# Causal attention pipelined by half a group instead of a whole one, with paired row maxima and single-head exponentials

**Trace summary.** The page is one execution under the profiler, slowest core; times in us unless marked ns, Lnnn a source line. Parts: engine busy times, 40 slices in busy tenths (PEclk is TensorE's granted clock), DMA queues, the critical chain, the costliest instruction groups (busy, mean ns, idle before and its releaser), DMA issues. The chain is left out here.

```text
span 3267.9 us, 42926 instructions
## 1 busy us (share of the span) xinstructions
PE 2563.5 (78%) x12543; PEld 1378.2 (42%) x12543; DVE 1938.9 (59%) x4351; ACT 1305.9 (40%) x2332; POOL 48.7 (1%) x69
## 2 busy tenths in 40 slices
PE   3188459995989758999999999995368787758796
PEld 1133236663557422334334333323235554445564
DVE  6859944444122448888878877824834469972323
ACT  2134323332331440566656656672135554412212
POOL 0000000000000002000000000000000000000000
PEclk7599779997999875899999999997689998969989
DMA  2100010000000132010111011001000000000000
GB/s 82 55 0 0 0 39 14 13 13 13 1 0 1 39 117 77 11 31 21 31 31 30 22 31 38 4 2 34 0 1 1 1 1 1 1 30 0 26 0 26
DMA packets 70599, 68.16 MB, mean 21 GB/s; under 512 B 12689, under 2 KB 68241, under 8 KB 70417
## 3 DMA queue, kind: packets, MB, share of 16 engines
q1 hardware_dynamic: 70416, 65.93, 6.8%
HBM read 48.72 MB, written 16.78 MB: 20 GB/s over the span
## 5 line engine op out<-in xcount | busy, mean ns | idle before, releaser
L1332 DVE TENSOR_REDUCE att_mx<-att_MX 128x1 f32<-128x512 f32 (+3 forms) x1280 | 706.8, 605 | 140.1 <-DVEq L1330 134.2
L1315 ACT ACTIVATE att_Pr<-att_ST 128x1024 f32<-128x1024 f32 (+3 forms) x640 | 550.8, 894 | 334.3 <-ACTq L1314 331.9
L1227 PE MATMUL att_MX<-att_K,att_Q 96*128 96x512 bf16 (+3 forms) x1280 | 469.5, 370 | 53.8 <-PEq L1224 49.9
L1196 PE MATMUL att_ST<-att_Q,att_K 99*128 99x512 bf16 (+3 forms) x1280 | 435.3, 353 | 16.1 <-PEq L1268 14.5
L1210 PE MATMUL att_OV<-att_Pr,att_Vg 128*32 128x512 f32 (+3 forms) x2560 | 301.1, 542 | 0.1
L1196 PEld LDWEIGHTS att_ST<-att_Q,att_K 99*128 99x128 bf16 x1280 | 122.4, 98 | 283.7 <-issue 232.7
L1227 PEld LDWEIGHTS att_MX<-att_K,att_Q 96*128 96x128 bf16 x1280 | 126.6, 99 | 226.2 <-issue 177.9
L712 PE MATMUL cmx_pF<-cmx_xm,cmw_Wfk 128*128 128x512 f32 x256 | 129.3, 653 | 22.5 <-PEq L710 22.5
L922 PE MATMUL ffn_pF<-ffn_fT,ffn_w1T 128*128 128x512 f32 x256 | 117.7, 616 | 17.3 <-PEq L920 17.3
L721 PE MATMUL cmx_pO<-cmw_Wfv,cmx_kf 128*128 128x256 f32 x512 | 114.6, 380 | 7.2 <-PEq L719 7.2
L1230 PE MATMUL att_MX<-att_above,identb 128*128 128x128 bf16 x512 | 119.5, 234 | 0.0
(11 more groups left out here) (331 smaller groups left out, 4049.9 us busy)
## 6 DMA issues: line engine op xcount, KB each, us to landing
qk_pieces<-qkv_piece SPq DMA_DIRECT2D x48, 256.0 KB, 2.8
att_Q<-qk_pieces SPq DMA_DIRECT2D x192, 64.0 KB, 2.2
att_K<-qk_pieces SPq DMA_DIRECT2D x192, 64.0 KB, 2.2
nrm_xin<-in_x SPq DMA_DIRECT2D x8, 512.0 KB, 3.8
cmx_xin<-in_x SPq DMA_DIRECT2D x8, 512.0 KB, 3.8
out<-x SPq DMA_DIRECT2D x8, 512.0 KB, 2.9
nrm_wmod<-in_L_wmod SPq DMA_DIRECT2D x2, 1536.0 KB, 10.0
ffw_w<-in_w SPq DMA_DIRECT2D x2, 1024.0 KB, 6.9
```

What stands on the lines that cost most here:

```text
L1196: mm = pe.matmul(ST[:, e % 2, hh, r0:], K[0:ROWS, eg[1], n // CT, h, n % CT * P:(n % CT + 1) * P], Q[0:ROWS, eg[1], c, h, r0:], start=True ...
L1227: mm = pe.matmul(bank[:, 0:cols], Q[0:KQ, mxg[1], c, h, rr * P:(rr + 1) * P], K[0:KQ, mxg[1], w, h, 0:cols], start=True, stop=not last)
L1315: act.activation(Pr[:, e % 4, :, r0:], ST[:, e % 2, :, r0:], ACT.Exp).then_inc(p_ready, 1)
L1332: return dve.tensor_reduce(mx[:, c % 2, h * CT + rr, w:w + 1], MX[:, (u[0] - 1) % 3, 0:cols], AX.X, ALU.max)
```

**Old kernel.**

- time, median of 3: 3270.8 us
- the profiled execution's span: 3267.9 us
- PE busy: 2563.5 us, 78%
- DVE busy: 1938.9 us, 59%
- ACT busy: 1305.9 us, 40%
- maxima alone (first group): from about 1230 us on, granted clock 0.50 to 0.61
- scores of the last group alone: until about 2230 us

**Task.**

```python
q, k, v = proj(wq, bq), proj(wk, bk), proj(wv, bv)      # (b, 16, t, 16)
scores = jnp.einsum('bhqd,bhkd->bhqk', q, k) * scale
mask = jnp.triu(jnp.full((t, t), NEG, jnp.float32), k=1)
attn = jax.nn.softmax(scores + mask, axis=-1)
out = jnp.einsum('bhqk,bhkd->bhqd', attn, v)
return out.transpose(0, 2, 1, 3).reshape(b, t, d) @ wo + bo
```

**Patch.** The two passes are now 22 steps apart instead of 40: scores of step j - 22 run beside maxima of step j, across the ends of the groups. The maxima of two heads are computed by two matmuls of 48 rows each, which sit at partitions 0 and 64 and hold three of the six piece products; a step issues its four maxima matmuls at its head, and VectorE reduces two banks (128 x 2 x 512) in one instruction. The scores of a step follow as two heads, the value product of the step before, and two heads. Scores lie in a ring of three banks, and ScalarE takes one head per exponential (128 x 512) where it took two. The pieces of the maxima are computed on GpSimd instead of VectorE. The loads of Q and K go by piece and by pair of heads (26 DMAs per chunk instead of 12), the first ones on two queues. In the output stores of the stage before, the constant 96 becomes the name `STORES`.

```diff
+    STEPS = [(c, n) for c in range(NC)[::-1] for n in range(CT * (c + 1))]
+    NS = len(STEPS)
+    LAG = 22
+    MAIN, REST = 3 * DA, 3 * DA
+    ENDS = {c: max(j for j, s in enumerate(STEPS) if s[0] == c) for c in range(NC)}
+    MAX_TURN = {(ENDS[c] + 2) % NS: c for c in range(NC)}
+    OUT_TURN = {(ENDS[c] + LAG + 2) % NS: c for c in range(NC)}
+    HEADS = NS * GH
+    MR = 3 * 2 * CT
+    N2 = 2 * B
...
-        Pr = r.sb("Pr", [P, 4, 2, CH])
+        Pr = r.sb("Pr", [P, 2, GH, CH])
-        mx = r.sb("mx", [P, 2, GH * CT, NC])
+        mx = r.sb("mx", [P, 2, 2, 2, CT, NC])
-        ST = r.ps("ST", [P, 2, 2, CH])
-        MX = r.ps("MX", [P, 3, CH])
+        ST = r.ps("ST", [P, 3, CH])
+        MX = r.ps("MX", [P, 2, 2, CH])
...
+        MAIN_OF = (0, 1, 0), (1, 0, 0)
+        REST_OF = ((0, 1, 2), (2, 1, 0)), ((1, 0, 1, 2), (2, 2, 1, 0))
+        ones_in = r.sem("ones_in")
+        LOADS = 16 * 2 * (2 * len(MAIN_OF[0]) + len(REST_OF[0][0]) + len(REST_OF[1][0]))
+        def st_bank(x):
+            return 1 if x == HEADS - 1 else x % 3
+        def exps_before(x, first):
+            if first and x < 3:
+                return 0
+            return {HEADS - 1: 2, 0: 0, 1: 2}.get(x, 0 if x % GH == 2 else 1)
+        def load(eng, i, a, c, which=(0, 1)):
+            for m in which:
+                for half in range(2):
+                    for at, pieces in ((64 * half, MAIN_OF[m]), (0 if half else MAIN + 3, REST_OF[half][m])):
+                        for n, x in enumerate(pieces):
+                            src = qk[m, x, bass.ds(i, 1), 64 * a + 32 * half:64 * a + 32 * half + 32, c * CH:(c + 1) * CH]
+                            eng.dma_start((Q, K)[m][at + DA * n:at + DA * n + DA, a, c, 2 * half:2 * half + 2],
+                                          src.rearrange("a (h d) t -> d (a h) t", d=DA)).then_inc(in_q[a][c], 16)
+        def max_rows(sp, a, c):
+            sp.wait_ge(mrow_ready, 1)
+            sp.sem_inc(mrow_ready, -1)
+            for half in range(2):
+                at = 64 * half + MAIN
+                sp.dma_start(Q[at:at + 3, a, c, 2 * half:2 * half + 2].rearrange("n h (r p) -> n (h r) p", p=P),
+                             mrow[half * MR:(half + 1) * MR, c]).then_inc(m_in[c], 16)
+        def sp_group(sp, g, old, fresh):
+            def renew(c):
+                if fresh is not None:
                     sp.wait_ge(qk_free, 1)
                     sp.sem_inc(qk_free, -1)
...
+                    load(sp, fresh[0], fresh[1], c)
+            renew(3)
+            if old is not None:
+                max_rows(sp, old[1], 0)
+            renew(2)
+            max_rows(sp, g[1], 3)
+            renew(1)
+            renew(0)
+            max_rows(sp, g[1], 2)
+            max_rows(sp, g[1], 1)
...
+        def pe_group(pe, mxg, old, first=False):
+            def maxima(c, n, p):
+                rr, w = n % CT, c - n // CT
+                cols = (rr + 1) * P if w == c else CH
+                if p == 0 and rr == 0 and c == NC - 1:
+                    pe.wait_ge(in_q[mxg[1]][w], LOADS)
+                    pe.sem_inc(in_q[mxg[1]][w], -LOADS)
+                pe.wait_ge(mx_free, 1)
+                pe.sem_inc(mx_free, -1)
+                for half in range(2):
+                    k = slice(64 * half, 64 * half + MAIN)
+                    mm = pe.matmul(MX[:, (u[0] + p) % 2, half, 0:cols], Q[k, mxg[1], c, 2 * half + p, rr * P:(rr + 1) * P],
+                                   K[k, mxg[1], w, 2 * half + p, 0:cols], start=True, stop=(w < c))
+                if w < c:
+                    mm.then_inc(mx_done, 1)
+            def masked(c, n, p):
+                rr, w = n % CT, c - n // CT
+                if w == c:
+                    for half in range(2):
+                        mm = pe.matmul(MX[:, (u[0] + p) % 2, half, rr * P:(rr + 1) * P], identb[:], above[:],
+                                       start=False, stop=True)
+                    mm.then_inc(mx_done, 1)
+            def scores_t(eg, e, h):
+                c, n = STEPS[e]
+                x = GH * e + h
+                need = exps_before(x, first and eg is mxg)
+                if need:
+                    pe.wait_ge(p_ready, need)
+                    pe.sem_inc(p_ready, -need)
                 r0 = (n - CT * c) * P if n >= CT * c else 0
-                h = 2 * (e % 2) + hh
-                mm = pe.matmul(ST[:, e % 2, hh, r0:], K[0:ROWS, eg[1], n // CT, h, n % CT * P:(n % CT + 1) * P],
-                               Q[0:ROWS, eg[1], c, h, r0:], start=True, stop=(n < CT * c))
+                rows = MAIN + 3 + REST if h < 2 else 64 + MAIN + 3
+                bank = ST[:, st_bank(x)]
+                mm = pe.matmul(bank[:, r0:], K[0:rows, eg[1], n // CT, h, n % CT * P:(n % CT + 1) * P],
+                               Q[0:rows, eg[1], c, h, r0:], start=True, stop=(n < CT * c))
                 if n >= CT * c:
-                    mm = pe.matmul(ST[:, e % 2, hh, r0:r0 + P], identb[:], below[:], start=False, stop=True)
-                if hh:
-                    mm.then_inc(st_done, 1)
-            def pv(c, n, e, a):
-                if n == 0 and (c < NC - 1 or before is not None):
+                    mm = pe.matmul(bank[:, r0:r0 + P], identb[:], below[:], start=False, stop=True)
+                mm.then_inc(st_done, 1)
+            def pv(eg, e):
+                c, n = STEPS[e]
+                if n == 0 and not (first and e == 0 and eg is mxg):
                     pe.wait_ge(o_ready, 1)
                     pe.sem_inc(o_ready, -1)
                 r0 = (n - CT * c) * P if n >= CT * c else 0
                 for h in range(GH):
-                    mm = pe.matmul(OV[32 * h:32 * h + 32, r0:], Vg[:, a, n, h], Pr[:, (e + h // 2) % 4, h % 2, r0:],
+                    mm = pe.matmul(OV[32 * h:32 * h + 32, r0:], Vg[:, eg[1], n, h], Pr[:, e % 2, h, r0:],
                                    start=(n == 0), stop=(n == CT * c + CT - 1), tile_position=(0, 32 * h),
                                    skip_group_check=True)
                 if n == CT * c + CT - 1:
                     mm.then_inc(ov_done, 1)
...
             u = [0]
...
+            for j in range(NS if mxg is not None else LAG + 2):
+                eg, e = now_at(j, mxg, old) if j < LAG or mxg is not None else (None, None)
+                if mxg is not None:
+                    for p in range(2):
+                        maxima(*STEPS[j], p)
+                    for p in range(2):
+                        masked(*STEPS[j], p)
                 if eg is not None:
...
+                    if first and e == 0:
+                        pe.wait_ge(ones_in, 32)
...
+                    for h in range(2):
+                        scores_t(eg, e, h)
+                eg_b, e_b = before_at(j, mxg, old)
+                if eg_b is not None:
+                    if mxg is None and e_b == NS - 1:
+                        pe.wait_ge(p_ready, 2)
+                        pe.sem_inc(p_ready, -2)
+                    elif e:
+                        pe.wait_ge(p_ready, 1)
+                        pe.sem_inc(p_ready, -1)
+                    pv(eg_b, e_b)
+                if eg is not None:
+                    for h in range(2, GH):
+                        scores_t(eg, e, h)
+                if mxg is not None:
+                    u[0] += 2
+                t_max, t_out = turns_at(j, mxg, old)
...
+        def act_out(act, c):
...
+            act.sem_inc(qk_free, 1)
+            if c == 0:
+                act.sem_inc(vg_free, 1)
+        def act_group(act, first=False):
+            for e, (c, n) in enumerate(STEPS):
+                r0 = (n - CT * c) * P if n >= CT * c else 0
+                for h in range(GH):
+                    act.wait_ge(st_done, 1)
+                    act.sem_inc(st_done, -1)
+                    act.activation(Pr[:, e % 2, h, r0:], ST[:, st_bank(GH * e + h), r0:], ACT.Exp).then_inc(p_ready, 1)
+                    if n == 0 and h == 2 and not (first and e == 0):
+                        act_out(act, (c + 1) % NC)
+        def dve_group(dve, mxg, old):
             ch = Chain(dve, steps)
-            def maxima(c, n, h):
+            def maxima(c, n, p):
                 rr, w = n % CT, c - n // CT
                 cols = (rr + 1) * P if n // CT == 0 else CH
                 dve.wait_ge(mx_done, 1)
                 dve.sem_inc(mx_done, -1)
                 u[0] += 1
-                return dve.tensor_reduce(mx[:, c % 2, h * CT + rr, w:w + 1], MX[:, (u[0] - 1) % 3, 0:cols], AX.X, ALU.max)
...
+            for j in range(NS if mxg is not None else LAG + 2):
                 if mxg is not None:
...
+                    c, n = STEPS[j]
+                    maxima(c, n, 0).then_inc(mx_free, 1)
+                    last = maxima(c, n, 1)
+                    if j == ENDS[c]:
+                        ch.link(last)
+                        dve.sem_inc(mx_free, 1)
+                        dve.tensor_reduce(mneg[:].rearrange("p s x -> p (s x)"),
```

(127 more changed lines are left out.)

139 lines of the change are left out of this document (63 added, 76 removed).

**Estimate beforehand.** The prediction took a loop from third score through two exponentials to value product, 2.7 us, to bound combined steps; 22 x 2.2 + 298 x 2.7 + 24 x 2.2 = 906 us against 996, forecasting 3175 us, between 3095 and 3235.

**Outcome.** The edit cost 0.96% of the run time.

The changed kernel takes 3301.4 us (median of 4, 3298.4 to 3303.1) against 3270.8: 1.0096 times the time before, 95% interval 1.0081 to 1.0110, so 31 us slower where 96 less had been forecast.

What follows compares the result with a forecast made beforehand.

Steps and rivals of the forecast that it cites:

- The loop of the full step: Combined steps: third head's score 0.51 us to its exponential, two exponentials, semaphore, value product; 2.7 us together, setting the step.
- Diagonal steps are shorter, turns of maxima and outputs add a little, so I take 2.7 as the mean: Combined steps of attention: shorter diagonal steps and small additions from turns leave a mean of 2.7 us over 298 steps.
- The turnings: Turns of maxima and outputs in combined steps: said to add a little, within the 2.7 us mean.
- What bound the kernel before: Old combined steps, 2.93 us: bound shared by VectorE's four reductions, 2.74 us, and TensorE, 1.76 plus an estimated 1.0 us.
- The start: Steps of maxima alone at the beginning of attention: 22 at an estimated 2.2 us each.
- The loads have slack: Loads in attention: slack with a period of over 100 us per group, on two queues at the start.
- The end: Steps of scores alone at the end of attention: 24 at an estimated 2.2 us each.
- The lag: Smaller lag removes 18 steps of maxima alone, 16 of scores alone, each 2.2 us, and makes 18 more combined.
- The rival of the forecast: Pairs not side by side, loop's wait added to TensorE's 2.8 us: 3.2 us a step, about 3330 us; slower: 0.10.
- The sum: Attention's stages: 22 x 2.2 + 298 x 2.7 + 24 x 2.2 = 906 us against 996 before, 90 us less.

**Why the prediction was wrong.**

The main cause: a combined step, one that does scores and maxima together, did not get shorter. It took 2.99 us on average after the change and 2.92 before, and there are 18 more of them (886 us against 811), which outweighs what the shorter lag saves at both ends (45 us). The forecast had 2.70. The loss of 31 us adds up from three parts: 18 more combined steps at 2.78 us, the mean of those without a turning, make about 50 us; the turnings, which now hold up TensorE in 58 steps instead of 27, make about 27 us; and 45 us come back at the two ends.

- *The loop of the full step: right.* TensorE issues a step's third score only behind the value product, and that product waits for the exponentials of the third and fourth scores of the step before. Third score, 0.51 us to its exponential, two exponentials, value product were forecast as 2.7 us together: measured 2.74, of which the hand-over from the last exponential to the product, put at 0.1 us, took 0.14. It is the loop and not VectorE's work, since with VectorE's reductions halved the full step stayed at 2.74 us, and with a third score ahead of the product as well it fell to 2.56 to 2.61.
- *"Diagonal steps are shorter, turns of maxima and outputs add a little, so I take 2.7 as the mean": the step that failed.* The kernel before has a full step of 2.90 us, and in one undisturbed group of 40 steps a mean of only 2.72 without its steps with turnings; the changed kernel has 2.74 in both. The forecast set the new full step against an old mean that held the turnings (2.92). It also counted on the steps at the diagonal to be shorter, which on average they no longer are: VectorE's hold on the ring of maxima keeps them long, since with its reductions halved the steps without a turning fell to 2.62 us in that group while the full step stayed. Of the 87 us by which the combined steps exceed 296 x 2.70 us, about 70 lie in the 58 steps with a turning, which take 3.91 us on average, and the rest in the others, at 2.78.
- *The turnings, called little.* In that group eight steps hold a turning, together 30.8 us, where four did with 17.1. A turned tile takes one of only two places in the ring of maxima, so the second pair of maxima waits for VectorE: 1.08 us in the trace, in a step of 4.31 us. With the output's turning left out that step mostly took 2.74 to 3.15 us, the combined stage 846 us instead of 886 and the kernel 3262.2 instead of 3301.4. So about 40 us go to the output's turning, more than the whole loss. The kernel before pays for its turnings too and was not run without them; above the mean of the other steps they take about 39 us in its trace and 65 in the changed one's. "PSUM — Partial Sum Buffer" of the Trainium skill, section "PSUM bank collisions raise a hardware error", says that two engines must not access the same partitions of one bank at once and that the program has to guard this with semaphores. The trace shows the program's own wait of this kind: the second pair starts 0.15 us after VectorE's last product has ended at 1755.33 us. No run left the wait out.
- *What bound the kernel before, misread.* VectorE's four reductions were put at 4 x 684 ns, 2.74 us, and called a bound shared with TensorE. They follow one another every 0.60 us and left VectorE 0.41 us idle in a full step of 2.90 us, which TensorE filled. TensorE's own full step was forecast to fall to about 2.4 us; with the third score ahead of the product and the reductions halved, its matmuls leave no gap and the step takes 2.56 to 2.61. So the new loop stood only about 0.1 us above TensorE's own work, and the most that could be had in a full step was 0.3 us, not 0.5.
- *The start.* 22 steps of maxima alone at 2.2 us, 48 us, were forecast; it took 77. TensorE waited 18.0 us for the first rows of maxima, which were queued behind 104 loads for the second group. "The loads have slack" was true of the loads and not of what stood behind them. With the rows ahead of the loads the kernel took 3282.4 us. The steps themselves took about 2.5 us, of which VectorE's two reductions, 1.13 us apart, make 2.26; the rest was not taken apart.
- *The end.* 24 steps of scores alone were put at 53 us and took 58.6, as the loop holds these too: 2.74 us a full step where the kernel before alternates 2.37 and 1.97.
- *The lag.* Not to blame between 22 and 38 steps: with 38 and all else changed the kernel took 3320.4 us, and its combined steps were as long. The old lag of 40 was not run with the new steps.
- *The rival of the forecast* (pairs that do not run side by side) did not happen: the two matmuls of a pair start 3 ns apart, and four maxima take 0.54 us instead of 0.88. TensorE got its gain, and waits took it back. That the waits come from the order of the program shows in the same work in another order: with the rows of maxima ahead of the loads, a third score ahead of the product, the second pair of maxima at the tail of the step and the turnings ahead of the product, the kernel took 3244.4 us, 0.9931 of the kernel before.
- *The sum.* Its stages give 90 us less than before, 3181 us; the 3175 of the forecast has no term for the other 6 us.

**What to carry to other kernels.**

Before a loop's new step is set against the old one, split the old mean by kinds of step: what is rare and long (a turning, a chunk's end) must stay on both sides of the sum. When tiles get wider and the ring that holds them shorter (here from three places to two), a guest in the ring can become a stop for the engine that fills it, so ask for each guest how long its reader holds its place and what the engine has to do in between. With the rows already ahead of the loads, spreading the two fills over the step and moving the turnings inside it took the kernel from 1.0044 to 0.9979 of the time before. And when loads are cut finer, look at what is queued behind them.

**What the runs showed of the hardware that was not expected.**

- Two matmuls of 48 rows at partitions 0 and 64 start 3 ns apart (1614.599 and 1614.602 us) though the program gives them no tile position. The first of them starts 0.31 us after the score matmul ahead of it, while a score follows a score by 0.23. "TensorEngine Tiling (Array Packing)" of the Trainium skill, section "Key Properties", says that a change of the tiling mode drains the engine. The 0.09 us of difference would fit that, but no run here varied it alone.
- In the changed kernel TensorE stood idle from 1594.2 to 1597.2 us, where its program goes from one turn of its loop to the next, and then had a granted clock of 0.50, the 1.2 GHz level, from 1598 to 1602 us. A value product in that stretch took 1.94 us instead of 1.07. After the clock's rise at the start the combined steps of the kernel before have two such falls, at 1671 and 1907 us, and those of the changed one three, at 1477, 1597 and 1839 us: 13.7 and 17.1 us at 0.50, so they explain little of the difference.
